# First expert layer two experts at a time, with a fourth weight buffer and output products that alternate between the halves of the output partitions

**Profiler page.** The page is one execution under the profiler, slowest core; times in us unless marked ns, Lnnn a source line. Parts: engine busy times, 40 slices in busy tenths (PEclk is TensorE's granted clock), DMA queues, the critical chain, the costliest instruction groups (busy, mean ns, idle before and its releaser), DMA issues.

```text
span 2797.4 us, 36012 instructions
## 1 busy us (share of the span) xinstructions
PE 2146.1 (77%) x13322; PEld 1586.1 (57%) x13322; DVE 1587.2 (57%) x3031; ACT 671.5 (24%) x1271; POOL 919.8 (33%) x928
## 2 busy tenths in 40 slices
PE   2999996545785468879789775948968999985892
PEld 2765674111233456666666564845647888865671
DVE  2643434888767986694893996683137413563011
ACT  1143420000005333342442534320023000220110
POOL 2211023777103444353453424447010440322012
PEclk9999997555677789989999897957989999996896
DMA  3060002101000000000000001045760210004463
GB/s 119 29 215 16 9 12 86 34 30 62 19 1 6 6 12 23 7 18 23 12 12 29 1 1 56 1 136 186 279 190 2 79 57 1 1 1 147 162 214 133
DMA packets 97741, 169.73 MB, mean 61 GB/s; under 512 B 20097, under 2 KB 62497, under 8 KB 97590
## 3 DMA queue, kind: packets, MB, share of 16 engines
q1 hardware_dynamic: 82630, 128.91, 13.8%
q0 software_dynamic: 12800, 32.85, 3.9%
q10 hardware_dynamic: 2160, 5.90, 0.5%
HBM read 131.65 MB, written 37.38 MB: 60 GB/s over the span
## 4 chain that ended last, share of the span: by engine, by line
PE 54%; DVE 27%; issue 6%; ACT 5%; DMA 3%; DVEq 2%; POOL 2%; SPq 1%; POOLq 0%; ACTq 0%
PE bank L589 13%; PE bank L591 13%; PE bank L590 13%; PE bank L585 10%; DVE WK L1659 5%; PE bank L720 3%; DVE WK L1597 3%; DVE WK L1690 3%; DVE WK L1666 2%; DVE WK L1598 2%; DVE R2t L1621 2%; ACT WK L1074 1%; PE bank L607 1%; DVE R1t L1686 1%; DVE WK L1688 1%
## 5 line engine op out<-in xcount | busy, mean ns | idle before, releaser
L1329 POOL TENSOR_TENSOR WK<-WK 125x250 f32<-125x250 f32 x225 | 175.1, 778 | 509.4 <-DVE WK L1666 495.7
L589 PE MATMUL bank<-WK 125*128 125x250 f16 x800 | 230.5, 288 | 74.1 <-DVE R2t L1700 31.3
L720 PE MATMUL bank<-WK 125*125 125x500 f16 x416 | 194.4, 588 | 110.6 <-DVE WK L1598 110.0
L1597 DVE TENSOR_SCALAR WK<-WK 125x125 f16<-125x125 f16 x416 | 201.3, 484 | 74.5 <-PE bank L720 46.5
L590 PE MATMUL bank<-WK 125*128 125x250 f16 x800 | 228.8, 286 | 0.0
L591 PE MATMUL bank<-WK 125*128 125x250 f16 x800 | 228.6, 286 | 0.0
L1659 DVE SCALAR_TENSOR_TENSOR WK<-MISC,WK 125x250 f32<-125x250 f32 x250 | 172.2, 753 | 51.2 <-ACT WK L1074 51.2
L720 PEld LDWEIGHTS bank<-WK 125*125 125x125 f16 x416 | 57.5, 191 | 239.9 <-DVE WK L1598 236.4
L1332 POOL TENSOR_TENSOR WK<-WK 125x1250 f16<-125x1250 f32 x50 | 134.2, 2684 | 73.3 <-ACT WK L1057 73.3
L1598 DVE TENSOR_SCALAR WK<-WK 125x500 f16<-125x500 f16 x416 | 145.9, 351 | 0.1
L589 PE MATMUL bank<-CTt,RTt 128*125 128x384 f16 x360 | 119.3, 331 | 22.6 <-DVE RTt L1475 13.2
(11 more groups left out here) (366 smaller groups left out, 5911.9 us busy)
## 6 DMA issues: line engine op xcount, KB each, us to landing
CTt<-in_L_ffn_W_dram POOLq DMA_DIRECT2D x16, 1152.0 KB, 10.0
WK<-in_L_ffn_wi_dram SPq DMA_DIRECT2D x11, 1152.0 KB, 5.7
WK<-in_L_ffn_wo_dram SPq DMA_DIRECT2D x11, 1152.0 KB, 8.4
WK<-scr_in SPq DMA_DIRECT2D x24, 384.0 KB, 3.1
R1t<-in_L_gnn_W_dram SPq DMA_DIRECT2D x64, 128.0 KB, 2.2
WK<-in_L_mix_W_qkv_dram SPq DMA_DIRECT2D x18, 384.0 KB, 3.4
scr_in<-CTt SPq DMA_DIRECT2D x1, 6912.0 KB, 30.2
WK<-in_L_mix_w_qkv_dram SPq DMA_DIRECT2D x18, 384.0 KB, 3.2
```

The lines of the kernel that those rows point to most:

```text
L589: nc.tensor.matmul(o, lhsT[0], rhs[0], start=first, stop=False)
L720: ins = nc.tensor.matmul(ps[0:TP, 0:500], oh_lo[q][0:TP, 0:TP], oh_key[q][0:TP, 0:500], start=False, stop=False)
L1329: do(g.tensor_tensor(S, U[0:TP, 0, :] if t == 1 else S, U[0:TP, t, :], ALU.add), sem("P_sums") if t == t0 + HT - 1 else None)
L1597: V.tensor_scalar(oh_lo[q][0:TP, 0:TP], iota16[0:TP, 0:TP], KL[0:TP, 1, q, bass.ds(g, 1)], None, ALU.is_equal)
```

**Starting point.**

| what | value |
|---|---|
| median of three runs | 2802.33 us |
| profiled execution | 2799.48 us, span 2797.4 us |
| PE busy | 2146.1 us, 77% of the span |
| DVE busy | 1587.2 us, 57% |
| ACT busy | 671.5 us, 24% |
| POOL busy | 919.8 us, 33% |
| DMA | 169.73 MB, 61 GB/s over the span |
| share of the chain that ended last | PE 54%, DVE 27%, issue 6%, ACT 5%, DMA 3% |

**Computes.**

```python
# D, F, E, CAP = 768, 384, 16, 64; everything float32
var = jnp.mean(jnp.square(x), axis=-1, keepdims=True)
normed = x * jax.lax.rsqrt(var + EPS) * ln_w
probs = softmax(einsum('bsd,de->bse', normed, w_router))
onehot = one_hot(argmax(probs, axis=-1), E)
priority = cumsum(onehot, axis=1)
keep = onehot * (priority <= CAP)             # an expert takes at most 64 rows
dispatch = keep[..., None] * one_hot((priority - 1.0).astype(int32), CAP)
expert_in = einsum('bsec,bsd->becd', dispatch, normed)
h = relu(einsum('becd,edf->becf', expert_in, wi))      # wi: E x 768 x 384
expert_out = einsum('becf,efd->becd', h, wo)           # wo: E x 384 x 768
combined = einsum('bsec,becd->bsd', dispatch, expert_out)
next_states = where(routed[..., None], combined, normed)
x = x + max(probs) * next_states
# then the graph layer of the second block, with the weight Wg1 (768 x 768)
```

**Patch.** The list of TensorE groups puts both hidden products of a pair ahead of the output products, and the output products of a pair share their groups: expert e writes partitions 0 to 63 and expert e + 1 partitions 64 to 127 of the same bank, one product of each in turn. VectorE copies 128 partitions at once, and one store keeps both experts. A fourth weight buffer lies in R2t; its first load waits until the rows that are there have been added to R1t. Weights are loaded two experts at a time, when the output products of the pair four experts earlier are complete. `gW_in`, which was in R2t, now lies in the first weight buffer; the gathers and the loads behind the layer wait until it has been split.

```diff
-        for d in range(2):
-            g += [("eh", e + d)] + [("eo", e + d, i) for i in range(2)]
+        g += [("eh", e + d) for d in range(2)] + [("eo", e, i) for i in range(2)]
...
-        EW = [wk(11108, 4608), wk(6500, 4608), RTt[:, 0:4608]]
+        EW = [wk(11108, 4608), wk(6500, 4608), RTt[:, 0:4608], R2t[:, 0:4608]]
...
-        gW_in = R2t[:, 0:4608].rearrange("p (k n) -> p k n", k=KD)
+        gW_in = wk(11108, 4608, "p (k n) -> p k n", k=KD)
...
-                sp.dma_start(scr_out[e * CAP:(e + 1) * CAP, :], oE[e % 2][0:CAP, :]).then_inc(sem(f"out_kept{e % 2}"), 16)
+                sp.dma_start(scr_out[e * CAP:(e + 2) * CAP, :], oE[e // 2 % 2]).then_inc(sem(f"out_kept{e // 2 % 2}"), 16)
...
-            for e in range(E0):
-                if e % 2 == 0 and e + 2 < E0:
+            sp.wait_ge(sem("kept_added"), 1)
+            weights_of(3)
+            for e in range(0, E0, 2):
+                if e + 2 < E0:
                     after("einT", e, 1)
                     load(ein, scr_in[(e + 2) * CAP:(e + 4) * CAP, :], "in_ein")
-                if e + 3 < E0:
-                    after("eo", e, 1)
-                    weights_of(e + 3)
-                if e + 3 == E0:
-                    after("eo", e, 1)
+                after("eo", e, 1)
+                if e + 4 < E0:
+                    weights_of(e + 4)
+                    weights_of(e + 5)
+                elif e + 4 == E0:
                     load(gW_in, kchunks(Wg1), "in_gW")
                 keep(e)
 
-            all_emptied(sp, "eo", E0 - 1, 1)
+            sp.wait_ge(sem("gW_split"), KD)
+            all_emptied(sp, "eo", E0 - 2, 1)
             load(grow2[:, 0, :], row(in_g).to_broadcast([128, D]), "in_ln")
...
                 for d in range(2):
-                    b = (e + d) % 3
-                    pe.wait_ge(sem(f"in_we{b}"), 32 * ((e + d) // 3 + 1))
+                    b = (e + d) % 4
+                    pe.wait_ge(sem(f"in_we{b}"), 32 * ((e + d) // 4 + 1))
                     ps = group("eh", e + d)
...
-                    emptied(pe, "eh", e + d)
-                    for i in range(2):
-                        ps = group("eo", e + d, i)
-                        for f in range(F0C):
-                            ins = mm(ps[0:CAP, 0:HALF], hE[d][:, f, :], woE[b][:, f, i * HALF:(i + 1) * HALF], f == 0, f == F0C - 1)
-                        close(ins)
+                emptied(pe, "eh", e)
+                emptied(pe, "eh", e + 1)
+                for i in range(2):
+                    ps = group("eo", e, i)
+                    for f in range(F0C):
+                        for d in range(2):
+                            ins = mm(ps[d * CAP:(d + 1) * CAP, 0:HALF], hE[d][:, f, :], woE[(e + d) % 4][:, f, i * HALF:(i + 1) * HALF], f == 0, f == F0C - 1)
+                    close(ins)
...
-            filled(pool, "eo", E0 - 1, 1)
+            pool.wait_ge(sem("gW_split"), KD)
+            filled(pool, "eo", E0 - 2, 1)
...
-            for e in range(E0):
-                if e >= 2:
-                    v.wait_ge(sem(f"out_kept{e % 2}"), 16 * (e // 2))
+            for e in range(0, E0, 2):
+                if e >= 4:
+                    v.wait_ge(sem(f"out_kept{e // 2 % 2}"), 16 * (e // 4))
                 for i in range(2):
                     filled(v, "eo", e, i)
-                    do(V.tensor_copy(oE[e % 2][0:CAP, i * HALF:(i + 1) * HALF], bank("eo", e, i)[0:CAP, 0:HALF]), freed("eo", e, i))
+                    do(V.tensor_copy(oE[e // 2 % 2][:, i * HALF:(i + 1) * HALF], bank("eo", e, i)[:, 0:HALF]), freed("eo", e, i))
```

More of the change, by code:

```diff
@@ L517, in keep @@
                     emptied(sp, "eo", e, i)
-                sp.dma_start(scr_out[e * CAP:(e + 1) * CAP, :], oE[e % 2][0:CAP, :]).then_inc(sem(f"out_kept{e % 2}"), 16)
+                sp.dma_start(scr_out[e * CAP:(e + 2) * CAP, :], oE[e // 2 % 2]).then_inc(sem(f"out_kept{e // 2 % 2}"), 16)
             def weights_of(e):
-                load(wiE[e % 3], kchunks(wi[e]), f"in_we{e % 3}")
-                load(woE[e % 3], kchunks(wo[e]), f"in_we{e % 3}")
+                load(wiE[e % 4], kchunks(wi[e]), f"in_we{e % 4}")
+                load(woE[e % 4], kchunks(wo[e]), f"in_we{e % 4}")
             weights_of(0)
@@ L1375, in _ @@
                 do.settle()
-            pool.wait_ge(sem("out_kept0"), 16 * E0 // 2)
-            pool.wait_ge(sem("out_kept1"), 16 * E0 // 2)
-            filled(pool, "eo", E0 - 1, 1)
+            pool.wait_ge(sem("out_kept0"), 16 * E0 // 4)
+            pool.wait_ge(sem("out_kept1"), 16 * E0 // 4)
+            pool.wait_ge(sem("gW_split"), KD)
+            filled(pool, "eo", E0 - 2, 1)
             for t in range(T):
@@ L1862, in _ @@
             for t in range(T):
-                do(V.scalar_tensor_tensor(R1[0:TP, t, :], R2[0:TP, t, :], gc[:, 11, t:t + 1], R1[0:TP, t, :], ALU.mult, ALU.add))
+                do(V.scalar_tensor_tensor(R1[0:TP, t, :], R2[0:TP, t, :], gc[:, 11, t:t + 1], R1[0:TP, t, :], ALU.mult, ALU.add), sem("kept_added") if t == T - 1 else None)
             do(V.tensor_reduce(degp[0:TP, :], CT[0:TP, :, :].rearrange("p t n -> p n t"), AX, ALU.add), sem("deg_parts"))
-            for e in range(E0):
-                if e >= 2:
-                    v.wait_ge(sem(f"out_kept{e % 2}"), 16 * (e // 2))
+            for e in range(0, E0, 2):
+                if e >= 4:
+                    v.wait_ge(sem(f"out_kept{e // 2 % 2}"), 16 * (e // 4))
                 for i in range(2):
                     filled(v, "eo", e, i)
-                    do(V.tensor_copy(oE[e % 2][0:CAP, i * HALF:(i + 1) * HALF], bank("eo", e, i)[0:CAP, 0:HALF]), freed("eo", e, i))
+                    do(V.tensor_copy(oE[e // 2 % 2][:, i * HALF:(i + 1) * HALF], bank("eo", e, i)[:, 0:HALF]), freed("eo", e, i))
             do.settle()
```

**Effect.** The kernel needs nearly the same time, 0.5% more.

The changed kernel takes 2817.07 us, the median of 14 runs (2810.47 to 2822.78), against 2801.69 us for the kernel before on the same chips. The ratio is 1.005, with a 95% interval of 1.0039 to 1.0062: slower by half a per cent, where a gain of 26 us was forecast.

What follows compares the result with a forecast made beforehand. TensorE was taken to set the expert layer's pace before the change, and transfers to limit it after, at some 16.5 us a pair. From 2802.3 us, 31 us gained and 4.5 us given back made about 2776 us, range 2763 to 2807.

Steps and rivals of the forecast that it cites:

- The kernel's pace in the layer is set by TensorE, 19.2 us a pair at full clock; what lies above it is the slow clock of the first pair and short waits.: First expert layer before the change: TensorE needs 19.2 us of the 20.6 us a pair, 165.2 us in all.
- Output products of the two halves run side by side, so a pair takes 14.7 us.: First expert layer: output products fall from 8.16 to 4.1-4.5 us a pair; with a hidden ReLU wait, 36 us less.
- 165.2 us become about 134 us.: First expert layer, first transpose to last product: some 16.5 us a pair after the change, 31 us gained.
- The transfers set a floor of 15.5 us a pair, and run nearly without a stop.: First expert layer: 5.5 MB a pair at about 357 GB/s; fourth buffer and early reload allow some 16.5 us a pair.
- The held gathers cost 4.5 us behind the layer.: Behind the first expert layer: gathers wait for the graph weight's split, ending at 2070.8 us; they started at 2066.27 us.
- The other side, as forecast: Expert layer: no float32 overlap, 3.4 us gained, 4.5 us lost, plus weight waits: 2808 us; no chance of its own given.

**Why the prediction was wrong.**

The change made the kernel slower by 0.5% (2817.07 against 2801.69 us) where 2776 us was forecast, outside the range of 2763 to 2807 us. In the profiles the expert layer grew by 6.2 us and the stretch behind it by 9.4 us.

**The main cause: TensorE's clock was at 1.2 GHz for 101 of the layer's 171 us, and that ate 34 of the 36 us that the faster products gained.** At full clock a pair of experts took 14.6 us instead of 19.1, 36 us less in eight pairs. Low clock cost 45.8 us in the changed layer (10.2 in its first pair, 35.6 in four others) against 12.2 before (6.2 and 6.0), 34 us more, and waits for input rows added 8.8 us. The hidden products stream only 64 columns for each load of 128 x 128 weights. In the changed kernel 72 of them follow one another, and in four of the seven pairs behind the first they ran wholly or mostly at half clock, 22.6 to 24.1 us a pair instead of 14.6. The number that shows it: with the input rows loaded early and each hidden product streaming 128 columns instead of 64, half of them for nothing, the clock stayed at 2.4 GHz behind the first pair, all pairs behind it took 14.6 us, the layer took 119.6 us and the kernel 2767.45 us; with the rows early and 64 columns the layer took 149.1 us and the kernel 2796.07 us. By the Trainium skill (TensorE: Matmul & The Clock Gate, "What's actually happening"), a gate sets the clock by how busy the engine has been of late; the runs agree, in that 28.6 us came back with more columns streamed.

Point by point:

- *The kernel's pace in the layer is set by TensorE, 19.2 us a pair at full clock; what lies above it is the slow clock of the first pair and short waits.* The pace was right, 19.1 us. The rest was misread: behind the first pair nothing waited, and the 6 us there were two falls of the clock, at 1945 and 1986 us. The granted clock of 0.91 over 1943 to 1983 us, in the window row of the kernel before, already held the first of them.
- *Output products of the two halves run side by side, so a pair takes 14.7 us.* The overlap was right, and the time at full clock: 8.16 us of output products became 4.1, and an undisturbed pair took 14.6 us. The Trainium skill (TensorE: Matmul & The Clock Gate, "Part 3: Packing small matmuls") says that outputs at different start partitions use different column groups and run at the same time; the trace agrees, in float32 and with two halves of 64.
- *165.2 us become about 134 us.* This is the step that failed: the term for the clock. It took all pairs but the first at full clock, so 8 pairs of 16.5 us make 132 of the 134 us and leave 2 us for the slow first pair, and it put falls of the clock in the other pairs at nothing, without a reason. They cost 35.6 us, and the slow first pair 10. The 15 us that the 134 us allowed for the transfers above TensorE's pace hid a part of this: with only the first pair slow, in the kernel with early rows and 128 columns, the layer took 119.6 us. The layer of the changed kernel adds up as eight pairs of 14.6 us, 116.8; 10.2 us for the slow first pair; 9.5, 9.2, 8.9 and 8.0 us for four slow pairs; and 8.8 us of waits for input rows: 171.4 us, as measured. With the order of before within a pair and the rows early (2814.86 us), the clock fell in four pairs too, but each cost 3.0 to 4.7 us, for there the clock came back within the output products directly behind the first hidden ones. Two experts' hidden products in a row ran on for up to 15.6 us at half clock first.
- *The transfers set a floor of 15.5 us a pair, and run nearly without a stop.* The floor was somewhat too high: with all pairs at 14.6 us the transfers kept up, at 376 GB/s over 40 us with the DMA engines busy throughout. But nearly without a stop they did not run: over the changed layer the DMA share was 0.62 (224 GB/s), below the 0.66 (234 GB/s) of before. What was missed is also their order. The next pair's input rows stood behind 4.7 MB of weights and came 1.9, 3.3 and 3.5 us late. Each of these waits was followed by a slow pair, as were all nine in the three profiles that have such waits; with the rows loaded two pairs ahead three of the seven pairs that followed one at full clock still fell, in two profiles. That earlier load brought 21 us (2817.07 to 2796.07 us), 8.8 of them the waits and the rest a shorter time at low clock.
- *The held gathers cost 4.5 us behind the layer.* The mechanism was right, the size was not: 9.4 us. The gathers started 5.7 us later relative to the layer's end (the split took until 2075.7 us, and the first gather started 1.1 us after it), and the first took 3.8 us longer until its row was used. Why is not shown; the loads of the next weights, issued within a microsecond of it, are the likely reason, since in the run told next the gather had 6 us ahead of these loads and needed 7.1 us instead of 15.0. With the wait for the split moved behind the first eight gathers the kernel took 2800.16 us, 17 us less; the first gathered row was used 11.3 us behind the layer's end instead of 25.1.
- *The other side, as forecast: no overlap of the halves, and a few waits for weights, 2808 us.* The time ended on that side for another reason. The overlap came, and what waited were the rows.

What stays open is whether the halved time of the output products by itself makes the falls more frequent. The two runs meant to put them in series didn't do so. How often the clock falls changes from run to run: with the rows early the ten times span 29 us, the shortest at a mean granted clock of 0.853 over the kernel and the longest at 0.841. Early rows, gathers not held and 128 columns were not run together.

**What to carry to other kernels.**

Before pricing a faster order at full clock, look at the clock's rows of the stretch and ask which products stream few columns per weight load: putting them together made each fall longer here (17 to 21 us low in the changed kernel, 7 to 10 us in the old order), and streaming more columns under the same weight load was free here (8.28 against 8.22 us) and brought 29 us. An average clock below 1.00 over a stretch without waits is a term of the sum of its own. When loads are bundled, see what small load now stands behind the bundle. A buffer that is moved to make room for another adds its own wait to whoever uses the new place next: ask for each user whether it needs the whole of it.

**What the runs showed of the hardware.**

- Output products of 384 columns into partitions 0 to 63 and 64 to 127 overlap fully in float32, 24 instructions in 4.1 us. They overlap even when the program has six instructions of one half ahead of six of the other: 4.7 us, with the second half's first record 0.68 us behind the first's, after three of the six. The Trainium skill (TensorE: Matmul & The Clock Gate, "Part 3: Packing small matmuls") says that products start strictly in the order of the program; by these records, they don't across the two halves, and 4.7 us for what takes 8.16 us one behind the other bears the overlap out.
- Work that is thrown away can make a kernel faster: hidden products of 128 instead of 64 columns, 2767.45 against 2796.07 us.
- Once at 1.2 GHz, the clock stayed there through whole runs of 72 hidden products of 64 columns (15.59 us), and came back within the output products. With 128 columns it came back within the first pair's hidden products themselves (at 1907 us, where they began at 1902.27 us).
- The DMA engines moved 376 GB/s over 40 us of the fastest run, against 275 GB/s in the kernel before.
